# Last feed-forward step of an attention and mixture-of-experts kernel: routed experts before the shared units, and four buffers for their rows

### What does this kernel compute?

```python
for j in range(C):
    residual = xf
    gate = (xf @ router_W[j] + router_b[j]) / TEMP
    ...
    weights = jax.nn.softmax(jnp.where(sel, gate, -jnp.inf), axis=-1)
    h = jnp.einsum('nh,ehi->eni', xf, exp_Wup) + exp_bup[:, None, :]
    h = jax.nn.silu(jnp.einsum('eni,eij->enj', h, exp_Wg) + exp_bg[:, None, :]) * h
    eo = jnp.einsum('eni,eih->enh', h, exp_Wdown) + exp_bdown[:, None, :]
    combined = jnp.einsum('ne,enh->nh', weights, eo)
    s = (xf @ share_Wup + share_bup).reshape(-1, NS, I)
    s = jax.nn.silu(s @ share_Wg + share_bg) * s
    share_out = (s @ share_Wdown + share_bdown).sum(axis=1)
    y = residual + combined + share_out
    xf = y * jax.lax.rsqrt(jnp.mean(y * y, axis=-1, keepdims=True) + EPS) * norm_w[j]
# then: out = layernorm(x + xf)
```

### Which lines change?

In the last step alone the units are taken in the order experts 0 to 5, then the two shared units. The sum of the two shared hidden tiles on GpSimd is left out there, and each shared tile has a down projection of its own, the second one in the two halves of the tail. Down projections start after unit 3 and two of them stand behind unit 5. On GpSimd the power for the norm of step 6 moves from behind expert 0 to behind expert 2, and the one for the layer norm of group 2 from behind expert 3 to behind expert 5. On VectorE the last scaling of group 2 moves from behind unit 5 to behind unit 6. In all steps the experts' hidden rows have four buffers in place of three.

```diff
+NHID = 4
-        hid_w = [sb(f"hid_w{r}", [P, GW]) for r in range(3)]
+        hid_w = [sb(f"hid_w{r}", [P, GW]) for r in range(NHID)]
...
+        def is_last(s):
+            return s + 1 == len(steps)
+
+        def weights_of(s, u):
+
+            if is_last(s):
+                return u
             return E + u if u < NS else u - NS
+
+        def unit_of(s, e):
+
+            return e if is_last(s) else NS + e
...
-                wait_from_1(pool, hid_done, N * s + NS)
-                pool.tensor_tensor(hid_sum[:], hid_s[0][:], hid_s[1][:], ALU.add).then_inc(hsum_done, 1)
+                if not is_last(s):
+                    wait_from_1(pool, hid_done, N * s + NS)
+                    pool.tensor_tensor(hid_sum[:], hid_s[0][:], hid_s[1][:], ALU.add).then_inc(hsum_done, 1)
...
-                    wait_from_1(pool, silu_done, N * s + NS + e + 1)
+                    wait_from_1(pool, silu_done, N * s + unit_of(s, e) + 1)
                     pool.wait_ge(wb_in[s % 2][e], 16 * (s // 2 + 1))
-                    if e >= 2:
-
-                        wait_from_1(pool, hid_done, N * s + NS + e - 1)
+                    if e >= 2 or is_last(s):
+
+                        wait_from_1(pool, hid_done, N * s + unit_of(s, e) - 1)
                     pool.tensor_tensor(silu_w[e % 2][:], silu[e % 2][:], wb_sb[s % 2][:, e, :], ALU.mult).then_inc(silu_w_done, 1)
                     if e == 0 and s > 1 and steps[s - 2][1] == C - 1:
                         rstd_end(steps[s - 2][0])
-                    if e == (0 if s + 1 == len(steps) else 2) and s:
+                    if e == 2 and s:
                         rms(s - 1)
-                    if e == 3 and s + 1 == len(steps):
+                    if e == E - 1 and is_last(s):
                         rstd_end(NG - 2)
...
-                if NS <= u < NS + 2:
+                if NS <= u < NS + 2 and not is_last(s):
                     wait_from_1(act, hid_done, N * s + u - 1)
                 else:
-                    wait_from_1(act, silu_w_done, E * s + (u - 1 if u < NS else u - NS - 1))
+                    wait_from_1(act, silu_w_done, E * s + (u - 1 if u < NS or is_last(s) else u - NS - 1))
...
+            def hid_w_free(s, e):
+
+                if e >= NHID:
+                    return (E + 1) * s + e - NHID + (1 if is_last(s) else 2)
+                last_use = max(f for f in range(E) if f % NHID == e % NHID)
+                return (E + 1) * (s - 1) + last_use + 2 if s else 0
...
-                    wait_from_1(dve, down_done, (E + 1) * s + (e - 1 if e >= 3 else e - 2))
-                    dst, factor = hid_w[e % 3], silu_w[e % 2]
+                    wait_from_1(dve, down_done, hid_w_free(s, e))
+                    dst, factor = hid_w[e % NHID], silu_w[e % 2]
...
                         behind(s - 1, {1: 2, 2: 3, 3: 6, 4: 7}.get(u, 0))
-                        if u == 5:
+                        if u == 6:
                             end(s - 1)
...
-                    elif u == 3:
-                        if s + 1 == len(steps):
+                    elif is_last(s):
+                        if u == 3:
 
                             wait_from_1(pe, ysum_done, s)
                             down(s, q, w_t[q], down_b_parts[:], True, False, range(TB, GT))
+                        for e in {3: (0,), 4: (1,), 5: (2, 3), 6: (4,), 7: (5,)}[u]:
+                            down_expert(s, e)
+                    elif u == 3:
                         pe.wait_ge(hsum_done, s + 1)
                         down(s, q, hid_sum, down_w[:, E, :], False, False).then_inc(down_done, 1)
...
+            end_step = len(steps) - 1
+            wait_from_1(pe, hid_done, N * end_step + E + 1)
+            down(end_step, 1, hid_s[0], down_w[:, E, :], False, False)
+            wait_from_1(pe, hid_done, N * end_step + E + 2)
             for half in range(2):
-                for e in (E - 2, E - 1):
-                    wait_from_1(pe, hid_done, N * (len(steps) - 1) + NS + e + 1)
-                    last = down(len(steps) - 1, 1, hid_w[e % 3], down_w[:, e, :], False, e == E - 1, range(TB * half, TB * half + TB))
-                last.then_inc(half_down, 1)
+                down(end_step, 1, hid_s[1], down_w[:, E, :], False, True, range(TB * half, TB * half + TB)).then_inc(half_down, 1)
```

More of the change, by code:

```diff
@@ L365, in m_rows_in @@
                               m_rows[2 * HU * u:2 * HU * (u + 1), :].bitcast(F32)).then_inc(m_in[b % NST][u], 16)
-        def weights_of(u):
+        def is_last(s):
[3 more added lines that the diff above has]
+                return u
             return E + u if u < NS else u - NS
+        def unit_of(s, e):
+            return e if is_last(s) else NS + e
         block = ctx.enter_context(nc.Block())
@@ L757, in silu_of @@
                 act.wait_ge(gate_done, N * s + u + 1)
-                if NS <= u < NS + 2:
+                if NS <= u < NS + 2 and not is_last(s):
                     wait_from_1(act, hid_done, N * s + u - 1)
                 else:
-                    wait_from_1(act, silu_w_done, E * s + (u - 1 if u < NS else u - NS - 1))
-                act.activation(silu[u % 2][:], gate_bank[u % 2], ACT.Silu, bias=gate_b[:, weights_of(u):weights_of(u) + 1]).then_inc(silu_done, 1)
+                    wait_from_1(act, silu_w_done, E * s + (u - 1 if u < NS or is_last(s) else u - NS - 1))
+                e = weights_of(s, u)
+                act.activation(silu[u % 2][:], gate_bank[u % 2], ACT.Silu, bias=gate_b[:, e:e + 1]).then_inc(silu_done, 1)
             def mean_square(s):
@@ L1029, in _ @@
             batch(B - 1, 2, True)
+            def hid_w_free(s, e):
[3 more added lines that the diff above has]
+                return (E + 1) * (s - 1) + last_use + 2 if s else 0
             def unit(s, u):
-                e = weights_of(u)
+                e = weights_of(s, u)
                 up_b = b_cols[:, e:e + 1] if e < E else b_cols[:, E + e:E + e + 1]
-                if u < NS:
+                if e >= E:
                     wait_from_1(dve, silu_done, N * s + u + 1)
-                    dst, factor = hid_s[u], silu[u]
+                    dst, factor = hid_s[e - E], silu[u % 2]
                 else:
                     wait_from_1(dve, silu_w_done, E * s + e + 1)
-                    wait_from_1(dve, down_done, (E + 1) * s + (e - 1 if e >= 3 else e - 2))
-                    dst, factor = hid_w[e % 3], silu_w[e % 2]
+                    wait_from_1(dve, down_done, hid_w_free(s, e))
+                    dst, factor = hid_w[e % NHID], silu_w[e % 2]
                 dve.wait_ge(up_done, N * s + u + 1)
@@ L1336, in gate @@
                 wait_from_1(pe, silu_done, N * s + u - 1)
-                three_passes(gate_bank[u % 2], gate_hi[:, weights_of(u), :], gate_lo[:, weights_of(u), :], s, gate_done)
+                three_passes(gate_bank[u % 2], gate_hi[:, weights_of(s, u), :], gate_lo[:, weights_of(s, u), :], s, gate_done)
             def gates(s):
@@ L1462, in up @@
                 wait_from_1(pe, hid_done, N * s + u - 1)
-                three_passes(up_bank[u % 2], up_hi[:, weights_of(u), :], up_lo[:, weights_of(u), :], s, up_done)
+                three_passes(up_bank[u % 2], up_hi[:, weights_of(s, u), :], up_lo[:, weights_of(s, u), :], s, up_done)
             def down_expert(s, e):
-                wait_from_1(pe, hid_done, N * s + NS + e + 1)
-                down(s, s % 2, hid_w[e % 3], down_w[:, e, :], False, e == E - 1).then_inc(down_done, 1)
+                wait_from_1(pe, hid_done, N * s + unit_of(s, e) + 1)
+                down(s, s % 2, hid_w[e % NHID], down_w[:, e, :], False, e == E - 1 and not is_last(s)).then_inc(down_done, 1)
             product_with_v(B - 1, 1, 3)
```

### Where does the old version spend its time?

How to read it: one execution, slowest core, us unless ns; L and a number is a source line. 1 busy time by engine, 2 the same in 40 slices (tenths; PEclk the granted TensorE clock), 3 DMA queues, 4 the chain that set the end, 5 groups by cost and what they waited for, 6 DMA issues and landing times.

```text
span 323.6 us, 6326 instructions
## 1 busy us (share of the span) xinstructions
PE 299.5 (93%) x2224; PEld 237.9 (74%) x2240; DVE 230.0 (71%) x534; ACT 146.9 (45%) x297; POOL 168.2 (52%) x251
## 2 busy tenths in 40 slices
PE   7999899999989999999989999999999999999860
PEld 3867557576667666677788888888888888888650
DVE  4567766878787877859676496684966759677775
ACT  3633364544646555568433433635335352254200
POOL 4950165854536445474362574716546274583754
PEclk9999999999999999999999999999999999999995
DMA  6767594041323110000514050240603205042111
GB/s 187 232 204 235 172 354 141 3 131 32 105 28 93 55 48 7 2 5 5 194 47 151 2 192 4 59 140 4 195 2 110 87 4 195 2 148 81 34 32 32
DMA packets 27540, 30.38 MB, mean 94 GB/s; under 512 B 3026, under 2 KB 18998, under 8 KB 27510
## 3 DMA queue, kind: packets, MB, share of 16 engines
q1 hardware_dynamic: 27012, 29.75, 29.1%
q10 hardware_dynamic: 498, 0.23, 0.3%
HBM read 22.27 MB, written 7.50 MB: 92 GB/s over the span
## 4 chain that ended last, share of the span: by engine, by line
PE 67%; DVE 11%; issue 9%; POOL 8%; ACT 2%; DMA 1%; POOLq 0%; ACTq 0%; DVEq 0%
PE banks L1316 19%; PE banks L1363 11%; PE banks L1246 7%; POOL silu_w L610 5%; PE banks L1273 4%; PE banks L1244 4%; PE banks L1255 4%; DVE m_neg L854 3%; PE banks L1259 2%; PE banks L1299 2%; PE banks L1217 2%; PE banks L1277 2%; PE banks L1203 1%; DMA w_in<-in_L_attn_Wq_dram 1%; PE banks L1186 1%
## 5 line engine op out<-in xcount | busy, mean ns | idle before, releaser
L1316 PE MATMUL banks<-f_hi,up_gate 128*128 128x512 f32 x256 | 97.1, 417 | 2.5 <-DVE hid_w L1043 2.0
L854 DVE TENSOR_REDUCE m_neg<-banks 128x2 f32<-128x512 f32 (+1 forms) x96 | 64.5, 687 | 25.6 <-PE banks L1246 24.5
L610 POOL TENSOR_TENSOR silu_w<-silu,wb_sb 128x512 f32<-128x512 f32 x48 | 62.3, 1311 | 20.7 <-ACT silu L763 15.7
L763 ACT ACTIVATE silu<-banks,gate_b 128x512 f32<-128x512 f32 x64 | 43.6, 684 | 46.3 <-PE banks L1316 29.7
L669 ACT ACTIVATE probs<-banks 128x1024 f32<-128x1024 f32 x64 | 48.4, 808 | 34.2 <-PE banks L1255 34.2
L1043 DVE SCALAR_TENSOR_TENSOR hid_w<-banks,b_cols,silu_w 128x512 f32<-128x512 f32 x48 | 35.8, 746 | 36.2 <-POOL silu_w L610 34.0
L1316 PEld LDWEIGHTS banks<-f_hi,up_gate 128*128 128x128 f32 x256 | 48.2, 188 | 13.0 <-DVE hid_w L1043 4.2
L1363 PEld LDWEIGHTS banks<-down_w,hid_w 128*128 128x128 f32 x384 | 50.1, 191 | 5.7 <-DVE hid_w L1043 1.7
L1363 PE MATMUL banks<-down_w,hid_w 128*128 128x128 f32 x384 | 50.8, 275 | 1.3 <-DVE hid_w L1043 1.3
L1316 PE MATMUL banks<-f_lo,up_gate 128*128 128x512 f32 x128 | 50.0, 391 | 0.0
L540 POOL TENSOR_TENSOR step<-step 1x1 f32<-1x1 f32 x64 | 11.7, 183 | 67.6 <-ACT probs L669 67.6
(11 more groups left out here) (175 smaller groups left out, 477.4 us busy)
## 6 DMA issues: line engine op xcount, KB each, us to landing
wb_sb<-w_rows SPq DMA_DIRECT2D x48, 256.0 KB, 4.5
q_st<-qk_rows SPq DMA_DIRECT2D x8, 384.0 KB
k_st<-qk_rows SPq DMA_DIRECT2D x32, 96.0 KB
x_sb<-in_L_attn_x_dram SPq DMA_DIRECT2D x4, 256.0 KB, 4.2
qk_rows<-qk_parts SPq DMA_DIRECT2D x2, 512.0 KB, 3.2
qk_rows<-qk_parts SPq DMA_DIRECT2D x1, 1024.0 KB, 4.6
qk_rows<-xb_sb SPq DMA_DIRECT2D x1, 1024.0 KB, 4.8
qk_rows<-x SPq DMA_DIRECT2D x1, 1024.0 KB, 5.2
```

Of the source, the lines that this page charges most:

```text
L610: pool.tensor_tensor(silu_w[e % 2][:], silu[e % 2][:], wb_sb[s % 2][:, e, :], ALU.mult).then_inc(silu_w_done, 1)
L763: act.activation(silu[u % 2][:], gate_bank[u % 2], ACT.Silu, bias=gate_b[:, weights_of(u):weights_of(u) + 1]).then_inc(silu_done, 1)
L854: dve.tensor_reduce(dst, max_bank[k % 2].rearrange("p (h k) -> p h k", h=heads), AX.X, ALU.max, negate=True).then_inc(max_done, 1)
L1316: last = pe.matmul(bank, w, f[s % NF][:], start=(k == 0), stop=(k == 2))
```

### What were the times without the change?

| | |
|---|---|
| median of 3 runs | 326.01 us |
| the profiled execution's own time | 325.63 us |
| its span | 323.6 us |
| TensorE matmuls / VectorE / ScalarE / GpSimd busy | 299.5 / 230.0 / 146.9 / 168.2 us |
| one weighting product on GpSimd (L610, mean of 48) | 1311 ns |
| one expert's hidden rows on VectorE (L1043, mean of 48) | 746 ns |
| one down projection of 4 tiles on TensorE (L1363, 8 matmul records) | 1.05 us |
| chain that ended last, whole span | PE 67%, DVE 11%, issue 9%, POOL 8% |

### What happened to the run time?

New time over old: 0.9983, so close to no change.

The changed kernel took 325.45 us (median of 20 runs, 325.08 to 326.54). In the same comparison the kernel before took 326.06 us (median of 20, 325.63 to 326.90). The ratio is 0.9983 with a 95% interval of 0.9976 to 0.9989, which is a gain of 0.55 us (0.4 to 0.8). The forecast was 1.35 us. The time lies inside the stated range of 323.8 to 325.6 us, but the gain is less than half of the one forecast, and 0.17% where a chance of 0.80 had been put on more than 0.2%.

The account below looks back on a forecast made before the run. TensorE bounds steps 0 to 6, GpSimd the last step's end before the change; the first half's sum moves from 314.10 to 312.75, so 326.0 - 1.35 = 324.65 us, predicted as 324.6, range 323.8 to 325.6.

Parts of the forecast that it names:

- GpSimd's wait and the power of group 2 leave the path of the last products: Last step: power behind all six products; then TensorE alone (0.7, 0.95, 0.95, 0.5, 0.15 us), first half's sum at 312.75.
- The last up product starts at the same time as before, 309.5: Last step, TensorE: start near 309.5 against 309.44 before, after VectorE's residual pass, hidden rows and moments end near 309.4.
- The delay travels: Last step: expert 1's product waits for group 1's variance, ends near 296.7; step 6's mean square 299.3, power 301.2.
- The fourth buffer brings little: Steps 0 to 6: TensorE is the bound there, so a fourth buffer for hidden rows brings little.
- The strongest way to the slower side: Last step: VectorE's residual pass and moments slip 2 to 3 us, holding the last hidden rows; end 326.9 us, slower 0.09.

### Why was the prediction right in direction and too large?

**The main cause of the measured outcome.** The change gained 1.43 us at the very end of the last step and lost 0.80 us ahead of that. The gain lies between TensorE's last up product and the residual sum with which the tail's first half begins on VectorE (4.66 us before, 3.23 after). The loss lies between the last up product and VectorE's residual pass of step 5, the four instructions early in the last step that add x to the normed rows of group 1 (18.90 us before, 19.70 after). The balance in the profiles is 0.63 us; measured were 0.55.

The gain is for the most part that GpSimd's wait for the variance of group 2, and the power behind it, no longer stand ahead of the last products. With only that power moved behind the last product, and the scaling that reads it behind the last hidden rows, in the old order of units, the kernel took 324.52 us where the kernel before took 326.34, more than the whole change gave. With it put back ahead of one product in the new order, the lower four of eight runs took 326.34 to 326.66 us (the median of all is 327.41) where before had 326.09. By the profiles about 0.4 us of what stood there before was a collision, though no run separates it from the wait: GpSimd's product for expert 5 took 1.71 us, where the median is 1.28, with VectorE's scaling of group 2 beside it (1.70 us, and 0.69 where it ran alone).

The loss comes from another collision that the new order made: GpSimd's first product of the step now runs beside the residual pass, which took 2.52 us and not 1.47. With that product held back until the pass was over, the changed kernel took 324.55 us (0.9950 of before, and 0.9983 without that), and the first sum started 1.03 us earlier.

Point by point:

- *GpSimd's wait and the power of group 2 leave the path of the last products; from the last up product on only TensorE counts, 3.25 us.* Right: it measured 3.23 us, and the six products ended at 306.72 and not at 312.50 (times from the span's start; the two profiles enter the last step 0.59 us apart).
- *The last up product starts at the same time as before, 309.5.* Wrong, and this is the step that failed: counted from the start of the residual pass of step 5 it came at 19.70 us and not at 18.90, 0.80 later. It rested on the variance of group 1 being ready at 294.1, copied from the trace of before, which is 3.60 us after the start of that pass. It was ready 4.64 us after it. VectorE's residual pass just ahead of it took 2.52 us and no longer 1.47, since the new order puts GpSimd's first product exactly beside it: one of its four instructions took 1.38 us where the median is 0.35. The trace of before had this price on show, as the same pass took 2.49 us in step 6, where products ran beside it. The prediction used that figure there and the undisturbed one here. With the collision taken away the last up product came at 18.66.
- *The delay travels: GpSimd's product for expert 1 behind the power of group 1, then the residual sum of step 6, its mean square and its power.* Right as a chain, and shown at two places. With group 1's power moved behind that product the kernel took 323.91 us, against 326.34 before, though the pass still took 2.51 us and was still on the chain that ended last. With the residual sum taken ahead of expert 1's hidden rows it took 323.78 us, against 326.09, though the pass and the product were as late as ever. The prediction carried this chain with the early variance and so found it harmless: it put the end of step 6's power at 301.2, which is 10.66 us after the start of the pass, and it came at 11.81.
- *The fourth buffer brings little.* Right for the old order of units: the kernel before with it took 326.36 us, against 326.34. In the new order it was not tested by itself.
- *The strongest way to the slower side: residual sum and power slip by 2 to 3 us and hold the last hidden rows.* This is the mechanism that acted, at a third of its size: the pass of step 6 started 0.78 us later and the last up product 0.80 us later, both counted from the residual pass of step 5. The prediction gave it as a way to a slower kernel and left it out of its sum.

The Trainium skill, in "SBUF — State Buffer", section "SBUF: two separate sides", says that VectorE and GpSimd share one pair of ports to SBUF as an exclusive lock: an instruction of VectorE with two SBUF inputs and one of GpSimd that reads SBUF don't overlap, and the later one is blocked until the first is over. The trace agrees in the main: the pass reads two tiles of SBUF, its instruction began 0.12 us after the product and ended 0.16 us after it, 1.38 us in all. That last stretch is shorter than the 0.35 us that the instruction takes alone, so the trace doesn't show that nothing of it ran while the product did. VectorE's hidden rows, of whose two tile inputs one lies in PSUM, ran beside GpSimd's products too and kept their time, 736 to 752 ns over 48 instructions in the kernel with four buffers alone.

### What carries over to other kernels?

Moving one engine's work to an earlier place changes what it runs beside; here a duration from the trace of before held only where its neighbour on the other engine stayed the same. Before such a move, look for the same instruction elsewhere in the trace beside the engine that is now coming, and take that duration. And where a small operation waits for another engine's late result (here a power of four numbers per partition, behind 2.88 us of waiting), ask what stands behind it in the same list: two lines that move it behind the last urgent operation gave over three times what the reordering of a whole step gave.

### What did the runs show of the hardware that was not expected?

- A wait can pay for itself. Holding GpSimd's product back by about 1 us for the end of a pass of VectorE took 1.03 us off the start of the last sum, as the pass (1.47 and not 2.52 us) stood on the path and the product did not.
- A gain elsewhere doesn't show that a collision is hidden. With group 1's power moved behind expert 1's product the kernel took 323.91 us though the pass stayed at 2.51 us, but the chain that ended last still ran through that pass. The kernel with both edits was not run.
- The power of 4 numbers per partition on GpSimd took 1.38 us where it came out of a wait for the variance and 1.01 us right behind a product. The wait need not be the reason: each of the long ones also ran beside VectorE's subtraction of the mean (0.68 us, started 0.1 to 0.2 us earlier). And the like power of an RMS norm, 1.04 us elsewhere, took 1.33 us in the kernel before without a wait, begun at 300.23 while VectorE's scaling of group 1 (299.98, 0.68 us) ran. No run separates the two.
